# Reordered queues in the first attention of a vision tower, and a set-up that clears padding alone

## What was changed

Five edits, all in `lsh_attention`. ScalarE runs `outputs` and `v_copy` ahead of the first exponential, and `same(1, 1)` between the first two exponentials. `guess` moves on VectorE from the step's end to behind `normal`, one step later (pair `s+4`), and `reciprocals` goes behind `products(1)`. GpSimd runs `less_max` of both images ahead of `newton`. SyncE stores and loads the deviations one step later (pair `s+3`), the store at the head of the step, and loads the first image's maxima (`keys_max(s, 1, 0)`) ahead of the variance row and the reciprocals. The set-up clears `vr` whole and only the padding of the other tiles, and no longer `nmb`.

```diff
--- before.py
+++ after.py
@@ -490,12 +490,19 @@
 
             @block.vector
             def _(dve):
-                cleared = (*xh, *qp, *bits, *vm, *vr, *nm, *nmb)
-                for b in cleared:
+                for b in vr:
                     nc.vector.memset(b[:], 0.0).then_inc(sem("cleared"), 1)
+                for b in xh:
+                    nc.vector.memset(b[:, :, T:TP], 0.0)
+                for b in (*qp, *bits):
+                    nc.vector.memset(b[:].rearrange("p g i t -> p (g i) t")[:, :, T:TP], 0.0)
+                for b in nm:
+                    nc.vector.memset(b[:, :, 4:32], 0.0)
+                for b in vm:
+                    nc.vector.memset(b[:].rearrange("p i h d -> p (i h) d")[:, :, D + 1:32], 0.0)
                 nc.vector.memset(half3[:], 1.5)
                 nc.vector.memset(eps[:], EPS_LN)
-                dve.wait_ge(sem("cleared"), len(cleared))
+                dve.wait_ge(sem("cleared"), len(vr))
                 dve.wait_ge(sem("const"), 16 * 7)
                 nc.vector.tensor_scalar(below[:], col[:, 2:3], -1.0, None, ALU.mult)
                 for b in vm:
@@ -532,6 +539,12 @@
 
                 def step(s):
                     i = s.i
+                    if s.has(3):
+                        p = s.mod(3, 2)
+                        sp.wait_ge(sem("rs"), (i + 4) * NEWTON_OPS)
+                        hold(sp, sem("pass"))
+                        after(sp, sem(f"rsb{p}"), 16 * s.half(3))
+                        sp.dma_start(std_dram[p, 0:N2].rearrange("(r c) -> r c", c=VC), rstd[:]).then_inc(sem("std_st"), 16)
                     if s.has(0):
                         keys_max(s, 0, 1)
                     if s.has(-1):
@@ -541,18 +554,23 @@
                         after(sp, sem("den"), 16 * (i - 2))
                         sp.dma_start(den_dram[p].rearrange("(j c) -> j c", j=4),
                                      osb[p][D:128:32].rearrange("j g t -> j (g t)")).then_inc(sem("den_st"), 16)
+                    if s.has(3):
+                        p = s.mod(3, 2)
+                        sp.wait_ge(sem("std_st"), 16 * (i + 4))
+                        hold(sp, sem("pass"))
+                        after(sp, sem("xh"), i + 2)
+                        sp.dma_start(rsb[p][:], std_dram[p, 0:N2].rearrange("(o c) -> o c", o=1).broadcast_to(
+                            [128, N2])).then_inc(sem(f"rsb{p}"), 16)
+                    if s.has(1):
+                        store_max(s, 0)
+                    if s.has(-1):
+                        p = s.mod(-1, 2)
                         sp.wait_ge(sem("den_st"), 16 * i)
                         hold(sp, sem("pass"))
                         after(sp, sem("rec"), i - 1)
                         sp.dma_start(den[:], den_dram[p].rearrange("(r c) -> r c", c=26)).then_inc(sem("den"), 16)
                     if s.has(1):
-                        store_max(s, 0)
-                    if s.has(4):
-                        p = s.mod(4, 2)
-                        sp.wait_ge(sem("rs"), (i + 5) * NEWTON_OPS)
-                        hold(sp, sem("pass"))
-                        after(sp, sem(f"rsb{p}"), 16 * s.half(4))
-                        sp.dma_start(std_dram[p, 0:N2].rearrange("(r c) -> r c", c=VC), rstd[:]).then_inc(sem("std_st"), 16)
+                        keys_max(s, 1, 0)
                     if s.has(5):
                         sp.wait_ge(sem("vrow"), i + 6)
                         hold(sp, sem("pass"))
@@ -564,17 +582,6 @@
                         hold(sp, sem("pass"))
                         after(sp, sem("att"), i - 2)
                         sp.dma_start(rec_dram[p].rearrange("(r c) -> r c", c=26), rec[:]).then_inc(sem("rec_st"), 16)
-                    if s.has(1):
-                        keys_max(s, 1, 0)
-                    if s.has(4):
-                        p = s.mod(4, 2)
-                        sp.wait_ge(sem("std_st"), 16 * (i + 5))
-                        hold(sp, sem("pass"))
-                        after(sp, sem("xh"), i + 3)
-                        sp.dma_start(rsb[p][:], std_dram[p, 0:N2].rearrange("(o c) -> o c", o=1).broadcast_to(
-                            [128, N2])).then_inc(sem(f"rsb{p}"), 16)
-                    if s.has(-1):
-                        p = s.mod(-1, 2)
                         sp.wait_ge(sem("rec_st"), 16 * i)
                         hold(sp, sem("pass"))
                         after(sp, sem("att"), i - 2)
@@ -783,16 +790,16 @@
                 def step(s):
                     if s.has(5):
                         square(s)
+                    if s.has(-1):
+                        outputs(s, -1, 1)
+                    if s.has(1):
+                        v_copy(s)
                     if s.has(0):
                         exponentials(s, 0, 0, 0)
-                    if s.has(-1):
-                        outputs(s, -1, 1)
-                    if s.has(1):
-                        v_copy(s)
+                    if s.has(1):
+                        same(s, 1, 1)
                     if s.has(0):
                         exponentials(s, 0, 0, 1)
-                    if s.has(1):
-                        same(s, 1, 1)
                     if s.has(5):
                         v_row(s)
                     if s.has(0):
@@ -858,7 +865,7 @@
                                             ALU.mult).then_inc(sem("xh"), 1)
 
                 def guess(s):
-                    nth = s.i + 5
+                    nth = s.i + 4
                     dve.wait_ge(sem("vc"), 16 * (nth + 1))
                     after(dve, sem("rs"), nth * NEWTON_OPS)
                     after(dve, sem("std_st"), 16 * nth)
@@ -891,19 +898,20 @@
                         max_rows(s, 0)
                     if s.has(3):
                         normal(s)
+                    if s.has(4):
+                        guess(s)
                     if s.has(-2):
                         divide(s)
+                    if s.has(1):
+                        products(s, 1)
                     if s.has(-1):
                         reciprocals(s)
                     if s.has(1):
-                        products(s, 1)
                         row_max(s, 1)
                     if s.has(6):
                         center(s)
                     if s.has(1):
                         max_rows(s, 1)
-                    if s.has(5):
-                        guess(s)
                 steps(dve, LEAD, LAG, LOOP0, step)
 
 
@@ -934,13 +942,11 @@
 
                 def step(s):
                     if s.has(0):
-                        for x in range(2):
-                            less_max(s, 0, x)
+                        for im in range(2):
+                            for x in range(2):
+                                less_max(s, im, x)
                     if s.has(4):
                         newton(s)
-                    if s.has(0):
-                        for x in range(2):
-                            less_max(s, 1, x)
                     if s.has(-3):
                         residual(s)
                 steps(pool, LEAD, LAG, LOOP0, step)
```

More of the change, by code:

```diff
@@ L785, in step @@
                         square(s)
-                    if s.has(0):
-                        exponentials(s, 0, 0, 0)
                     if s.has(-1):
@@ L792, in step @@
                     if s.has(0):
-                        exponentials(s, 0, 0, 1)
+                        exponentials(s, 0, 0, 0)
                     if s.has(1):
                         same(s, 1, 1)
+                    if s.has(0):
+                        exponentials(s, 0, 0, 1)
                     if s.has(5):
```

## What the kernel has to compute

```python
q = (x @ Wq + bq).reshape(b_, s_, H, D)
v = (x @ Wv + bv).reshape(b_, s_, H, D)
proj = jnp.einsum('bshe,ey->bshy', qa, hyperplanes)   # qa: q and a column of ones
bits = (proj >= 0).astype(jnp.int32)
bkt = ...                                             # the five bits as a number, by head and token
scores = jnp.einsum('bhid,bhjd->bhij', qh, qh) / math.sqrt(E)
same = (bkt[:, :, :, None] == bkt[:, :, None, :]).astype(scores.dtype)
att = jax.nn.softmax(scores * (C - 2.0 + same), axis=-1)
out = jnp.einsum('bhij,bhjd->bhid', att, vh)
```

## Baseline

| | before |
|---|---|
| median of three runs | 3165.37 us |
| profiled execution, its own time | 3149.75 us |
| its span in the trace | 3147.9 us |
| PE busy | 2659.8 us (84%) |
| DVE busy | 2007.9 us (64%) |
| POOL busy | 1712.8 us (54%) |
| ACT busy | 1614.4 us (51%) |

### One profiled run, no edit

One profiled execution on the slowest core, in us unless ns is written; L12 is line 12 of the kernel. 1 busy time (PEld: TensorE's weight loads), 2 busy tenths in 40 slices (PEclk: granted clock), 3 DMA queues, 4 the chain that ended last, 5 costly groups with the idle time before them and its releaser, 6 DMA issues. The chain is left out here.

```text
span 3147.9 us, 91697 instructions
## 1 busy us (share of the span) xinstructions
PE 2659.8 (84%) x33498; PEld 1755.8 (56%) x33499; DVE 2007.9 (64%) x3894; ACT 1614.4 (51%) x2625; POOL 1712.8 (54%) x2925
## 2 busy tenths in 40 slices
PE   3996788887888888775999999999999992888887
PEld 2443454444454445442566666666666661777776
DVE  8895777777677767762456666666666663455554
ACT  3553666666666666651555555555555540444443
POOL 3883777676777777762244444444444455333333
PEclk8997999999999999995999999999999995999999
DMA  6321454445554544450111111111211111555554
GB/s 258 113 91 30 142 150 145 150 145 149 145 149 146 159 136 149 145 156 24 28 50 56 57 56 57 56 57 56 91 56 58 56 55 59 175 178 180 176 181 140
DMA packets 218013, 351.29 MB, mean 112 GB/s; under 512 B 65456, under 2 KB 122928, under 8 KB 216496
## 3 DMA queue, kind: packets, MB, share of 16 engines
q1 hardware_dynamic: 200256, 296.83, 31.5%
q0 software_dynamic: 15232, 37.98, 3.3%
q10 hardware_dynamic: 2160, 11.45, 0.9%
HBM read 299.40 MB, written 46.57 MB: 110 GB/s over the span
## 5 line engine op out<-in xcount | busy, mean ns | idle before, releaser
L917 POOL TENSOR_TENSOR lsh_scr<-lsh_scr,lsh_nmb 128x507 f32<-128x507 f32 x512 | 583.8, 1174 | 271.4 <-DMA lsh_nmb<-maxima 267.6
L1439 DVE TENSOR_REDUCE att_nmx<-att_s 128x6 f32<-128x1014 f32 x256 | 310.7, 1214 | 270.4 <-PE att_s L1176 270.2
L736 ACT ACTIVATE lsh_scr<-lsh_scr 128x1014 f32<-128x1014 f32 x256 | 267.9, 1047 | 361.3 <-POOL lsh_scr L917 360.1
L1345 ACT ACTIVATE att_prob<-att_s 128x1014 f32<-128x1014 f32 x256 | 260.2, 1017 | 191.7 <-PE att_s L1176 190.5
L1614 POOL DMA_INDIRECT t_sorted<-att_rows,att_dest x192 | 189.2, 986 | 289.0 <-DVE att_dest L1542 243.3
L1771 POOL DMA_INDIRECT out<-moe_ys,moe_ids x176 | 170.2, 967 | 295.7 <-DVE moe_ys L1871 290.9
L818 DVE SCALAR_TENSOR_TENSOR lsh_scr<-lsh_fac,lsh_s 128x2028 f32<-128x2028 bf16 x128 | 288.2, 2252 | 66.7 <-PE lsh_s L603 66.4
L826 DVE TENSOR_REDUCE lsh_nm<-lsh_scr 128x12 f32<-128x2028 f32 x128 | 290.3, 2268 | 4.4
L752 ACT ACTIVATE lsh_fac<-lsh_s,lsh_col 128x2028 bf16<-128x2028 f32 x128 | 249.8, 1951 | 57.4 <-PE lsh_s L603 55.8
L1808 PE MATMUL moe_y<-hT,moe_hid 128*128 x1408 | 202.5, 287 | 36.4 <-issue 32.4
L229 PE MATMUL tok_pst<-tok_xg,tok_w 128*128 128x384 f32 (+1 forms) x520 | 192.0, 525 | 42.1 <-DMA tok_w<-in_wtok 29.5
(11 more groups left out here) (259 smaller groups left out, 6452.9 us busy)
## 6 DMA issues: line engine op xcount, KB each, us to landing
lsh_nmb<-maxima SPq DMA_DIRECT2D x128, 676.0 KB, 4.3
moe_w<-in_w SPq DMA_DIRECT2D x176, 256.0 KB
lsh_nmb<-maxima SPq DMA_DIRECT2D x256, 169.0 KB, 4.7
moe_xs<-t_sorted SPq DMA_DIRECT2D x176, 129.0 KB
att_rb<-reciprocals SPq DMA_DIRECT2D x64, 338.0 KB
tok_blk<-in_xblk SPq DMA_DIRECT2D x14, 896.0 KB, 4.6
hT<-in_ximg ACTq DMA_DIRECT2D x8, 1352.0 KB, 17.3
tok_pat<-in_xpatch SPq DMA_DIRECT2D x13, 832.0 KB, 6.2
```

The source lines that it names most:

```text
L736: fn(p[:, 2 * x:2 * x + 2, :], p[:, 2 * x:2 * x + 2, :], ACT.Exp, scale=scale).then_inc(sem("exp"), 1)
L917: nc.gpsimd.tensor_tensor(v, v, nmb[im][:, :, j, :], ALU.add).then_inc(sem("sub"), 1)
L1345: fn(prob[im][:, j:j + 2, :], ps_s[:, j:j + 2, 0:3 * T], ACT.Exp, scale=scale).then_inc(sem("exp"), 1)
L1439: nc.vector.tensor_reduce(nmx[im][:, :, 32 * j + D:32 * j + D + 33:32].rearrange("p x j -> p j x"), ps_s[:, j:j + 2, 0:3 * T].rearrange("p ...
```

## Timing with the edit

Change in run time: +3.0%.

The kernel became slower: 3264.86 us (median of four, 3252.04 to 3265.63) against 3164.43 us before (median of four), a ratio of 1.0301 (95% interval 1.0272 to 1.0329). The profiled execution has a span of 3263.0 us.

A forecast was written before the change was run, and what follows sets the result against it. It took a ring of waits in the first attention, 17.4 us per step, as the bound; 60 steps times 1.4 us (84 us) plus about 6 us of set-up gave 90 us, from 3165 to 3075 us, range 3035 to 3135.

The forecast's parts named there:

- a ring of waits sets the pace, not a full engine: In the first attention no engine is full; a ring of waits sets the pace, 17.4 us per step.
- the factor for the second image starts about 2.2 us earlier: On ScalarE, the second image's factor, right behind the first exponential ending at 806.92, starts about 2.2 us earlier than 809.19.
- TensorE can take it: With value copies first, the variance matmul's 2.04 us wait goes, so TensorE can take the earlier factor for the second scores.
- the step then shortens by 1.4 us, 84 us in all: In the first attention, 1.4 us of the factor's 2.2 us counted as gain, over 60 steps: 84 us.
- The sum: The forecast's gain: 60 steps times 1.4 us, 84 us, and about 6 us of set-up, in all 90 us.
- GpSimd's wait for maxima would shrink: Maxima stored and loaded earlier shorten GpSimd's wait for their DMA, 4.42 us in the step shown.
- The strongest way to the other side: Later deviations and the load behind Newton's end make that ring 18 us, 3195 us; slower by over 1%: chance 0.07.
- The 6 us that were put for the load: Estimate for the second image's maxima load behind Newton's end, in a ring of near 15 us with differences and Newton.
- The set-up's 6 us: The set-up's memsets run from 260.6 to 271.6 us; about 6 of these 11 us go.

## Afterwards

### Why the prediction was wrong

It forecast 3075 us (3035 to 3135); the kernel took 3264.86 us, 3.0% slower than before.

**The main cause of the loss.** The change puts the guess behind the norm on VectorE, ahead of the second products, at the time when GpSimd computes differences. The norm's median length went from 0.50 to 1.20 us, two of the guess's three operations from 0.15 and 0.16 to 1.11 and 1.13 us: 2.6 us more a step, in front of the operation for which everything else was made ready earlier. With only the guess moved to an earlier place on VectorE, its two operations took 0.16 us each at the median and the kernel 3164.84 us, 1.0037 times the kernel before, timed along with it, instead of 1.0301: nearly the whole loss came back. The norm stayed at 1.21 us there; its part was not undone alone.

That the extra length is waiting for GpSimd is read from the company that the operations keep. Norm (two SBUF inputs) and guess (`tensor_scalar` from SBUF) are long where differences run beside them. In the kernel before, a row maximum (`tensor_reduce`) ran from 804.37 to 806.64 us and a division (one input in PSUM) from 812.19 to 812.70 us, both inside differences (803.54 to 808.09 and 811.79 to 816.35 us), and neither kind was ever longer than usual:

```profile
L826 DVE TENSOR_REDUCE lsh_nm<-lsh_scr x115: 2267/2267/2270, 402.9 to 1395.0; 128x12 f32<-128x2028 f32 x115
L877 DVE TENSOR_TENSOR lsh_att<-lsh_rbc,lsh_g x58: 506/507/508, 410.8 to 1399.2; 128x338 f32<-128x338 f32 x58
```

The Trainium skill, SBUF — State Buffer, section "Who interferes with whom", says that VectorE and GpSimd share a port pair as an exclusive lock: a VectorE instruction with two SBUF inputs contends with a GpSimd instruction that reads SBUF, `tensor_scalar` is among those that can contend, and `tensor_reduce` never does on Trainium2. The rows agree.

**That a ring of waits sets the pace, not a full engine:** right. A step took 17.3 us before and 19.0 us after, with no instruction added on any engine. Before, TensorE was busy 81% and VectorE 72% of 400 to 1400 us.

**That the factor for the second image starts about 2.2 us earlier, and that TensorE can take it:** right, even low for the factor. Counted from the first products, over the steps of 400 to 1392 us, the factor started after 6.8 us before and 4.2 us after at the median, the second scores after 8.8 and 6.9 us.

**That the step then shortens by 1.4 us, 84 us in all:** this is the step that failed. The second products, counted in the same way, started after 10.8 us before and 11.1 us after, so nothing of the gain reached them. The sum followed the factor through ScalarE and TensorE and left out VectorE's own queue ahead of the products. With the change it was the norm's wait for its load and the long norm and guess that used it up. With ScalarE's new order alone in the kernel before, the reciprocals waited 2.4 us a step for their load, the second products came after 10.3 us and the kernel took 0.9991 times the time before.

**What made a lost gain a real loss:** TensorE had its other work done early and idled 3.2 us a step until the late products freed the banks of the scores, 0.8 us before. In the half step behind the second products the granted clock had been 1.00 (2.4 GHz) in 50 of 56 steps. Now it was 0.78 or less, a mixture of the two levels 1.2 and 2.4 GHz, in 48 of 51, and the mean of that half rose from 6.55 to 8.00 us. That is 1.45 of the 1.76 us that a step grew between 400 and 1392 us. With only the guess moved TensorE idled 2.0 us there, and 31 of 56 halves ran at 1.00. No part of this was in the sum. That the idling lowers the clock is read from these rows; no run changed the clock alone.

**That GpSimd's wait for maxima would shrink:** wrong. It waited 291 us in 1000 us, 233 before. With the guess ahead of the signs and the norm behind the second products (3164.12 us, ratio 1.0011), every product followed its scores and the time was still that of before, with GpSimd waiting 234 us. But there the guess met the differences again (0.90 us for its first operation) ahead of the signs, and with them of the second scores. In the kernel before with ScalarE's new order, the reciprocals behind the second products and the first image's maxima stored and loaded earlier, the second products came after 8.4 us, but the other half of the step grew from 6.5 to 9.1 us (3185.83 us, ratio 1.0093); there guess and SyncE waited for stores and loads. So no run had VectorE free of waits in both halves, and whether 16 us a step can be had stays open. The traces point to the maxima's way through SyncE's queue and memory to GpSimd; that was not isolated.

**The strongest way to the other side,** Newton's end holding the loads of the second maxima, 18 us a step and 3195 us: the right side, but not what happened here. Moving only the guess took nearly all of the loss away and left the order of that queue as it was. A wait of this kind can be made: with the deviations' store, which waits for Newton's end, put ahead of the second maxima's store, a step took 18.2 us and the kernel 3213.14 us. The 6 us that were put for the load had no row behind them; the profile page of the changed kernel gives 4.2 to 4.6 us from issue to landing at the median, without the wait in the queue.

**The set-up's 6 us:** 4.7 us, from the start of the first products.

### What to carry to other kernels

When an edit makes one input of an operation earlier, list everything ahead of that operation on its own engine and ask for each when its load lands and what GpSimd is doing then. Tiny VectorE operations on SBUF such as these were cheap only where GpSimd was idle or its operations were tiny as well: in the kernel before the norm ran beside Newton's 0.2 us operations and kept its 0.50 us. Place them by the other engine's timeline, not by their length. Look also at what TensorE does while it waits: here an idle stretch went with a lower clock, and so with a longer time for the matmuls behind it. In a ring tuned over five queues, moving one wait often uncovers another, so time the parts of such an edit one by one.

### What the runs showed that was not expected

An operation on 26x13 values took 1.1 us instead of 0.15 us beside a stream of 1.2 us differences, and one right behind another paid again: first and third operation of the guess were held, the second, right behind the first, was not (0.154 us median). The wait is inside the operation's length, so the list of waits does not show it; the same line's lengths in two traces do.

The half step behind the second products took 6.4 to 6.7 us at a granted clock of 1.00, about 7.6 us at 0.77 and mostly 8.4 to 8.8 us at 0.60.
